# Expert passes of 29 double and 12 single entries instead of 38 double ones

### Which function is being tuned?

```python
xn = _layernorm(x)
x = x + attention(xn, ...) + ffn(xn, ...)      # attention: causal, linear, per sequence

# ffn, E = 8 experts, FF = 256, K = 2
gates = _sinkhorn((einsum('btd,ed->bte', x, router_w) + router_b) / temp)
topk_vals, topk_idx = jax.lax.top_k(gates, K)
topk_gates = topk_vals / (sum(topk_vals) + 1e-08)
g = relu(einsum('btd,edf->btef', x, wg))
p = einsum('btd,edf->btef', x, wp)
all_out = einsum('btef,efd->bted', g * p, wo)
expert_out = sum(take_along_axis(all_out, topk_idx) * topk_gates)
```

### Which lines change?

A pass has 29 entries of two tiles (256 tokens) and 12 of one tile (128 tokens); the first pass begins with the short ones, the second ends with them. A class is now padded to a multiple of 128 rows. Rows are loaded from a tile number that VectorE has put in a table and SyncE reads into a register for each entry. Short entries use the whole float32 up weights, loaded again into a tile of their own (two transfers of 1 MB near the end of the attention stage), in full-precision products of 128 columns. The tables take more operations on VectorE, in groups 3, 4, 5, 6, 8, 9 and 11. VectorE's half of a weight split comes one group later than ScalarE's. The DRAM tables have one more block of 256 rows to clear.

```diff
-    NE = NT // 2 + K - 1
+    NBLOCK = NT // 2 + K - 1
+    PAIRS = (NT - K + 1) // 2
+    SINGLES = NT + K - 1 - 2 * PAIRS
+    NE = PAIRS + SINGLES
...
+    def width(n):
+        return 1 + ((n % NE >= SINGLES) if n < NE else (n % NE < PAIRS))
+
+    def listed(n):
+        return (n + PAIRS) % NE if n < NE else n - NE
+
+    def tiles_before(n):
+        return sum(width(m) for m in range(n))
+
+    def pairs_before(n):
+        return sum(width(m) == 2 for m in range(n))
+
+    def gone_after(n):
+        return 16 * sum(width(m) for m in range(n % NB, n + 1, NB))
...
-            def load_row(n, source, target):
-                q = n % NB
+                         blank[:, 0:ROW_UP].unsqueeze(1).to_broadcast([P, 2 * (NBLOCK + 1), ROW_UP])).then_inc(upper_cleared, 16)
+
+            def load_row(n, source, columns):
+                q, tiles = n % NB, width(n)
                 if n >= NB:
-                    sp.wait_ge(row_out[q], 32 * turn_of(n - NB))
-                sp.dma_start(target, source).then_inc(row_in[q], 16)
-
-            for e in range(1, E):
-                if e < E - 1:
-                    sp.wait_ge(o_ready, FREED_BY[e] + 1)
-                else:
-                    sp.wait_ge(o_chunk, G)
+                    sp.wait_ge(row_out[q], gone_after(n - NB))
+                first = sp.value_load(row_tile[:, n // NE, listed(n):listed(n) + 1], min_val=0, max_val=2 * NBLOCK)
+                if NE <= n < NE + PAIRS:
+                    sp.wait_ge(landed, sp.value_load(need_no[:, n - NE:n - NE + 1], min_val=1, max_val=NE))
+                if n == NE + PAIRS:
+                    sp.wait_ge(landed, NE)
+                sp.dma_start(row[:, q, 0:tiles, 0:columns],
+                             source.rearrange("(t p) r -> p t r", p=P)[:, bass.ds(first, tiles), :]).then_inc(row_in[q], 16)
+
+            for e in range(1, E - 1):
+                sp.wait_ge(o_ready, FREED_BY[e] + 1)
                 load_expert(e)
+            sp.wait_ge(q_ready, NG)
+            sp.dma_start(w_whole[:, :, 0:FF], wg.rearrange("e p f -> p e f")).then_inc(whole_loaded, 16)
+            sp.dma_start(w_whole[:, :, FF:2 * FF], wp.rearrange("e p f -> p e f")).then_inc(whole_loaded, 16)
+            sp.wait_ge(o_chunk, G)
+            load_expert(E - 1)
+            sp.wait_ge(route_dve, TABLES_STEP)
             sp.wait_ge(scattered, 16 * NT)
-            for i in range(NE):
-                load_row(i, by_lower.rearrange("(t k p) r -> t p k r", k=2, p=P)[i], row[:, i % NB])
-            sp.wait_ge(route_dve, TABLES_STEP)
-            for i in range(NE):
-                sp.wait_ge(landed, sp.value_load(need_no[:, i:i + 1], min_val=1, max_val=NE))
-                load_row(NE + i, by_upper.rearrange("(t k p) r -> t p k r", k=2, p=P)[i],
-                         row[:, (NE + i) % NB, :, 0:ROW_UP])
+            for n in range(NE):
+                load_row(n, by_lower, ROW)
+            for n in range(NE, 2 * NE):
+                load_row(n, by_upper, ROW_UP)
...
                     act.wait_ge(u_up, n - 1)
-                act.activation(w_now[:, n % 2, :], w_split[:, bass.ds(number, 1), 0:4 * FF].rearrange("p a f -> p (a f)"),
-                               ACT.Copy).then_inc(w_copied, 1)
+                if width(n) == 1:
+                    act.activation(w_plain[:, n % 2, 0:2 * FF], w_whole[:, bass.ds(number, 1), :].rearrange("p a f -> p (a f)"),
+                                   ACT.Copy).then_inc(w_copied, 1)
+                else:
+                    act.activation(w_now[:, n % 2, :], w_split[:, bass.ds(number, 1), 0:4 * FF].rearrange("p a f -> p (a f)"),
+                                   ACT.Copy).then_inc(w_copied, 1)
 
...
-                act.wait_ge(g_up, n + 1)
                 if n >= 2:
                     act.wait_ge(h_done, n - 1)
-                act.activation(relu[:, n % 2], psum[:, 2 * (n % 2), :], ACT.Relu).then_inc(relu_done, 1)
-
+                if width(n) == 1:
+                    act.wait_ge(u_up, n + 1)
+                    act.activation(relu[:, n % 2, 0:FF], psum[:, 2 * (n % 2), 0:FF], ACT.Relu).then_inc(relu_done, 1)
+                else:
+                    act.wait_ge(g_up, n + 1)
+                    act.activation(relu[:, n % 2], psum[:, 2 * (n % 2), :], ACT.Relu).then_inc(relu_done, 1)
+
+            act.wait_ge(whole_loaded, 32)
...
+            def pair_bounds():
+                link(dve.tensor_scalar(pair_sum[:], class_sum[:], -float(P), None, ALU.add))
+                link(dve.tensor_scalar(pair_no[:], pair_sum[:], W.bit_length() - 1, None, ALU.arith_shift_right))
+                link(dve.tensor_copy(pairs_f[:], pair_no[:]))
+                link(dve.tensor_tensor(single_f[:], class_tilesf[:], pairs_f[:], ALU.subtract))
+                dve.wait_ge(pack_ready, PACK + 8)
+                step(dve.tensor_scalar(wide[:, 0], before_wide[:], pairs_f[:], None, ALU.mult))
+                link(dve.tensor_scalar(wide[:, 1], before_wide[:], single_f[:], None, ALU.mult))
+                assert chain[0] == WIDE_STEP, chain[0] - WIDE_STEP
+
+            def save_bounds():
+                dve.wait_ge(o_ready, EARLY + 1)
+                dve.wait_ge(route_pe, PE_WIDE)
+                link(dve.tensor_copy(bounds[:].rearrange("o w a k -> o (w a k)"), psum[0:1, 7, WIDE]))
...
+            def class_lengths():
+                step(dve.tensor_tensor(len_s[:], singles_to[:, :, 1:], singles_to[:, :, 0:K], ALU.subtract))
+                link(dve.tensor_tensor(blocks_before[:], pairs_to, singles_to, ALU.add))
+                step(dve.tensor_tensor(len_b[:], blocks_before[:, :, 1:], blocks_before[:, :, 0:K], ALU.subtract))
+                step(dve.scalar_tensor_tensor(single_from[:], pairs_to[:, :, K:K + 1].to_broadcast([1, 2, K + 1]), 2.0,
+                                              singles_to, ALU.mult, ALU.add))
+                link(dve.tensor_tensor(in_later, over_entries(pairs_to[:, :, 1:K], NE), over_classes(pair_at[:], K - 1),
+                                       ALU.is_le))
+                step(dve.tensor_scalar(pair_end[:], pairs_to[:, 0, 1:], float(PAIRS), None, ALU.min))
+                link(dve.tensor_tensor(pair_part, in_later, over_entries(len_s[:, :, 0:K - 1], NE), ALU.mult))
+
+            def pair_places():
+                step(dve.memset(entry_cls[:, :, NE:], 0.0))
+                step(dve.tensor_reduce(entry_cls[:, :, 0:NE], in_later, AX_X, ALU.add))
+                link(dve.tensor_reduce(pair_sum_s, pair_part, AX_X, ALU.add))
+                step(dve.tensor_tensor(pair_len[:], pair_end[:, 1:], pair_end[:, 0:K - 1], ALU.subtract))
+                link(dve.scalar_tensor_tensor(tile_f, pair_sum_s, 2.0, tile_at[:].unsqueeze(1).to_broadcast([1, 2, NE]),
+                                              ALU.mult, ALU.add))
+
+            def single_places():
+                link(dve.tensor_tensor(single_later, over_entries(single_from[:], SINGLES),
+                                       over_classes(tile_at[:, entry_singles], K + 1), ALU.is_le))
+                step(dve.tensor_reduce(single_cls, single_later[:, :, :, 1:K], AX_X, ALU.add))
+                link(dve.tensor_tensor(single_part, single_later[:, :, :, 1:K], over_entries(len_b[:, :, 1:], SINGLES),
+                                       ALU.mult))
+                link(dve.tensor_reduce(single_tile, single_part, AX_X, ALU.add))
+                link(dve.tensor_tensor(single_tile, single_tile, len_b[:, :, 0:1].to_broadcast([1, 2, SINGLES]), ALU.add))
+                step(dve.tensor_scalar(single_tile, single_tile, -1.0, 2.0, ALU.add, ALU.mult))
+                link(dve.tensor_tensor(single_cls, single_cls, entry_cls[:, :, entry_singles], ALU.subtract))
+                step(dve.tensor_tensor(change, single_cls, single_later[:, :, :, 0], ALU.mult))
+                link(dve.tensor_tensor(single_tile, single_tile, tile_f[:, :, entry_singles], ALU.subtract))
+
+            def choose_singles():
+                step(dve.tensor_tensor(entry_cls[:, :, entry_singles], entry_cls[:, :, entry_singles], change, ALU.add))
+                link(dve.tensor_tensor(single_tile, single_tile, single_later[:, :, :, 0], ALU.mult))
+                link(dve.tensor_tensor(tile_f[:, :, entry_singles], tile_f[:, :, entry_singles], single_tile, ALU.add))
+                link(dve.scalar_tensor_tensor(change, tile_f[:, :, entry_singles], -2.0 * NBLOCK, single_later[:, :, :, K],
+                                              ALU.add, ALU.mult))
+                link(dve.tensor_tensor(tile_f[:, :, entry_singles], tile_f[:, :, entry_singles], change, ALU.subtract))
+                step(dve.tensor_copy(row_tile[:], tile_f))
                 link(dve.tensor_scalar(entry_cls[:, 1, 0:NE], entry_cls[:, 1, 0:NE], 1.0, None, ALU.add))
-                dve.wait_ge(pack_ready, PACK)
+
+            def entry_numbers():
                 link(dve.tensor_tensor(shifted, entry_cls.rearrange("o a (r k) -> o (a r) k", k=PACK),
```

(109 more changed lines are left out.)

63 lines of the change are left out of this document (34 added, 29 removed).

### What does the profiler show before the change?

The page is one execution under the profiler, slowest core; times in us unless marked ns, Lnnn a source line. Parts: engine busy times, 40 slices in busy tenths (PEclk is TensorE's granted clock), DMA queues, the critical chain, the costliest instruction groups (busy, mean ns, idle before and its releaser), DMA issues.

```text
span 403.8 us, 8701 instructions
## 1 busy us (share of the span) xinstructions
PE 357.2 (88%) x2716; PEld 320.9 (79%) x2716; DVE 273.2 (68%) x705; ACT 247.7 (61%) x447; POOL 276.9 (69%) x368
## 2 busy tenths in 40 slices
PE   0599799799889989989999999999999999999940
PEld 0489478576776777775899999999899999999940
DVE  3988689977778777662567666666666666666630
ACT  1689644216656656542677777777587777777710
POOL 3587999637766546464177777777767777777772
PEclk9999999959999999999999999999999999999995
DMA  6999999953442313224766677666644555555200
GB/s 190 300 340 334 335 316 294 303 153 107 142 128 89 114 59 130 96 94 146 251 181 187 211 199 209 193 198 188 171 118 131 145 151 151 158 153 155 79 30 1
DMA packets 63613, 69.94 MB, mean 173 GB/s; under 512 B 6451, under 2 KB 58431, under 8 KB 63569
## 3 DMA queue, kind: packets, MB, share of 16 engines
q1 hardware_dynamic: 52960, 47.66, 43.4%
q0 software_dynamic: 9152, 21.19, 14.6%
q10 hardware_dynamic: 1456, 0.53, 0.6%
HBM read 28.03 MB, written 43.70 MB: 178 GB/s over the span
## 4 chain that ended last, share of the span: by engine, by line
PE 72%; DVE 10%; issue 4%; ACT 4%; DMA 3%; POOL 3%; ACTq 2%; POOLq 0%; DVEq 0%
PE psum L1480 16%; PE psum L1467 9%; PE psum L1469 9%; PE psum L1468 9%; PE psum L1453 4%; PE psum L1301 4%; PE psum L1359 4%; PE psum L1192 3%; PE psum L1245 2%; PE psum L1283 2%; DMA bias_row<-in_L_attn_gate_b 2%; PE psum L1286 2%; PE psum L1248 2%; PE psum L1367 2%; PE psum L1247 2%
## 5 line engine op out<-in xcount | busy, mean ns | idle before, releaser
L466 POOL DMA_INDIRECT by_upper<-row x76 | 74.9, 985 | 34.7 <-issue 17.7
L673 ACT ACTIVATE w_now<-w_split 128x1024 fp32r x76 | 80.3, 1059 | 25.7 <-PE psum L1469 23.5
L1467 PE MATMUL psum<-xT_high,w_now 128*128 128x256 f32 x304 | 92.0, 303 | 1.1 <-issue 0.8
L480 POOL DMA_INDIRECT out<-row x76 | 74.7, 983 | 24.9 <-issue 17.7
L458 POOL DMA_INDIRECT by_lower<-rows,slot_u x64 | 63.4, 990 | 40.0 <-DVE rows L872 23.1
L1469 PE MATMUL psum<-xT_high,w_now 128*128 128x256 f32 x304 | 85.7, 282 | 0.0
L1468 PE MATMUL psum<-xT_low,w_now 128*128 128x256 f32 x304 | 85.6, 281 | 0.0
L1129 DVE TENSOR_TENSOR hT<-relu,psum 128x512 f32<-128x512 f32 x76 | 52.3, 688 | 45.1 <-PE psum L1469 40.5
L1480 PE MATMUL psum<-w_expert,hT 128*128 x608 | 80.5, 275 | 0.5 <-issue 0.5
L1480 PEld LDWEIGHTS psum<-w_expert,hT 128*128 128x128 f32 x608 | 74.6, 192 | 0.8 <-issue 0.8
L686 ACT ACTIVATE relu<-psum 128x512 f32<-128x512 f32 x76 | 45.4, 598 | 24.0 <-PE psum L1469 24.0
(11 more groups left out here) (219 smaller groups left out, 605.3 us busy)
## 6 DMA issues: line engine op xcount, KB each, us to landing
by_lower<-blank SPq DMA_DIRECT2D x1, 9880.0 KB, 35.2
row<-by_lower SPq DMA_DIRECT2D x38, 260.0 KB, 3.9
by_upper<-blank SPq DMA_DIRECT2D x1, 9804.0 KB, 68.9
row<-by_upper SPq DMA_DIRECT2D x38, 258.0 KB, 3.1
rows<-in_L_attn_x SPq DMA_DIRECT2D x8, 512.0 KB, 8.2
by_upper<-row POOLq DMA_INDIRECT x76
out<-row POOLq DMA_INDIRECT x76
w_expert<-in_L_ffn_wg SPq DMA_DIRECT2D x8, 128.0 KB, 2.3
```

Source lines behind the costliest of these rows:

```text
L466: pool.indirect_dma_start(by_upper, bass.IndirectOffsetOnAxis(ap=row[:, q, k, SLOT_UP:SLOT_UP + 1].bitcast(U32), axis=0), row[:, q, k, 0:R ...
L480: pool.indirect_dma_start(out_rows, bass.IndirectOffsetOnAxis(ap=row[:, q, k, TOKEN:TOKEN + 1].bitcast(U32), axis=0), row[:, q, k, BASE], ...
L673: act.activation(w_now[:, n % 2, :], w_split[:, bass.ds(number, 1), 0:4 * FF].rearrange("p a f -> p (a f)"), ACT.Copy).then_inc(w_copied, 1)
L1467: pe.matmul(target, high, x_high, start=True, stop=False)
```

### What were the times without the change?

| what | value |
|---|---|
| median of 3 runs | 406.18 us (404.32 to 407.19) |
| profiled execution, its own time | 405.57 us |
| its span in the trace | 403.8 us |
| TensorE busy | 357.2 us (88%) |
| VectorE busy | 273.2 us (68%) |
| ScalarE busy | 247.7 us (61%) |
| GpSimd busy | 276.9 us (69%) |
| attention and routing end (last scatter's issue) | about 187 us |
| first row turned by TensorE in the expert passes | 192.5 us |
| TensorE busy from 280 to 390 us | 107.55 of 110 us, granted clock 1.00 |

### What happened to the run time?

Faster: a run takes 3.6% less time than it did.

| what | before | after |
|---|---|---|
| median | 405.37 us (403.95 to 407.19, 10 runs) | 390.03 us (388.59 to 393.78, 10 runs) |
| ratio | | 0.9639, 95% interval 0.9603 to 0.9676 |
| profiled execution, its own time | 405.57 us | 392.94 us |
| its span | 403.8 us | 391.2 us |
| TensorE busy | 357.2 us | 347.8 us |

The kernel became 15.3 us faster (405.37 - 390.03), where 9.7 had been forecast from 406.18 us; 390.03 lies 0.03 us inside the range of 390 to 403, and 6 of the 12 executions on record took less than 390 us.

What follows compares the result with a forecast made beforehand. The prediction took TensorE to bound both expert passes. Passes -9.6, trailing stores -2, attention stage -1, hand-over +1 and stalls +2 summed to -9.6 us, giving 396.5 us, between 390 and 403.

Steps and rivals of the forecast that it cites:

- In both expert passes TensorE sets the pace: Both expert passes: the second product of each entry begins 2.54 us after the previous entry's, with only TensorE's work between.
- Two passes save 9.6 us, by 29 x 2.54 + 12 x 1.5 instead of 38 x 2.54: Expert passes: each goes from 96.5 to 91.7 us of TensorE time, so two save 9.6 us.
- GpSimd's trailing saves 2 at the end: End of the second pass: twelve short entries let GpSimd's stores catch up with TensorE by about 2 us.
- A short entry costs 1.5 us of TensorE: Expert passes: six products of 0.22 us and one transposition of 0.19 make 1.5 us per one-tile entry.
- Moving VectorE's half of the split a group later gains up to 3.8 us, the table operations cost half of 5, net 1: Attention stage: six waits for ScalarE go, up to 3.8 us; table operations take some 5, half exposed; net gain about 1.
- Reading the tile number makes the hand-over to the first pass about 1 us longer: Before the first pass: the tile number is read only after the last scatter, lengthening the hand-over by about 1 us.
- I allow 2 us for stalls of the row loads by their register reads: Row loads: each now carries a register read of the tile number; 2 us allowed for stalls.
- The rival in which row loads fall to one per 2.5 us: Row loads: register reads hold each at 2.5 us, 24 short entries lose 24 us, giving 418.5 us; slower had chance 0.07.

### Why was the prediction right in direction and near the edge in size?

**The measured outcome and its main cause.** The prediction was 396.5 us, between 390 and 403. The kernel went from 405.37 to 390.03 us, ratio 0.9639 (0.9603 to 0.9676), 15.3 us less. The main cause is that GpSimd issues 12 stores fewer. Both expert passes of the kernel before, and the second of the changed one, are paced by GpSimd, which needs 1.288 us for each 128-row indirect store (0.98 us busy, 0.30 between two) and has no gap between the first and the last store of the second pass: 75 steps in 96.60 us before, 69 in 88.89 after. With six extra stores and no extra product the changed kernel took 399.05 us, 9.0 more, and its second pass of stores lasted 96.59 us again. With two thirds of the up products of the second pass left out, the kernel before took 403.86 us against 405.25, ratio 0.9972 (0.9936 to 1.0008); with them left out of both passes 405.32 against 405.01. Counted from first to last store, the passes did not move either: the second took 96.66 us against 96.60, and with the products left out of both the first took 97.08 against 97.11.

Stores are not all of it. With six stores of the second pass left out and all products kept, the kernel before took 401.27 us against 405.01, and the pass shrank by 4.3 us. The change takes away stores and TensorE's work together, and its second pass shrank by 7.7. So 4.3 of the 7.7 us come from the stores alone; the other 3.4 needed TensorE to have less to do as well, since it is only 1.5% the faster of the two.

The Trainium skill, page "Perfetto Trace Analysis", section "What 'DMA-bound' means", gives the issuing engine as one of the things on which a DMA-bound kernel can be bound, and says that the window profiled there is the making of descriptors, not the movement of data. The traces agree that the issuing engine was the bound: stores every 1.29 us while the 16 DMA engines were busy for 0.55 of the stretch with full products and 0.53 with reduced ones. What GpSimd does within a store's 0.98 us no run shows.

**"In both expert passes TensorE sets the pace": wrong.** This is the step that failed, and that the forecast held all the same is luck: TensorE's 2.54 us and GpSimd's 2.58 us per double entry lie so close that a sum over the wrong engine came out near. It rested on a chain of waits that ran through TensorE alone, 2.54 us per double entry (and TensorE was busy for all of the 65 us from 310 to 375). GpSimd's row in the same profile gave 2 x 1.29 = 2.58 us per double entry. The prediction had both numbers and gave the pass to the smaller one, since the chain did. The chain is followed back from the last instruction, and where two engines both ran without a gap, as here, it showed one of them. The lag showed the other: the last result (VectorE's sum for the last tile) was ready at 389.4 us, and the last store began 6.8 us later. After the change the lag is 2.3 us (382.7 and 384.96).

**"Two passes save 9.6 us, by 29 x 2.54 + 12 x 1.5 instead of 38 x 2.54, and GpSimd's trailing saves 2 at the end": the sum was near, the reasons not.** From the first store of the first pass to the last of the second the traces give 3.6 + 7.7 - 1.6 = 9.7 us, and 1.3 us more behind it, against 11.6 forecast. By the results that follow from TensorE's products the second pass shrank by 2.1 us only (from 388.82 - 296.33 to 382.35 - 291.96), not by 4.8: in its short entries TensorE waited three times, 0.60 to 0.65 us, for rows whose buffers had not been stored yet. By stores it shrank by 7.7, which is 6 x 1.288. In the first pass the same six stores gave 3.6 us, since its short entries come first: there TensorE gives a result every 1.5 us, slower than GpSimd could store, and GpSimd is idle up to 1.4 us between stores until it has caught up. Between the last store of the first pass and the first of the second the trace of after has 4.6 us, 1.6 more than that of before; GpSimd waits there for the landing of its last stores (3.59 us). Little of this can be put down to the change: with VectorE's half of the split moved alone, and with six stores left out in the second pass, the same boundary took 4.3 and 4.2 us. So the 3.0 us of the trace of before is low, and the passes may have saved up to 1.3 us more than the 9.7.

**"A short entry costs 1.5 us of TensorE": right.** Two follow each other at 198.29 and 199.83 us.

**"Moving VectorE's half of the split a group later gains up to 3.8 us, the table operations cost half of 5, net 1": net near, both terms dependent on each other.** From attention group 3 to group 15 the traces give 88.4 us before and 86.5 after, so 1.9 net. The later split alone makes it 84.2 and took the kernel to 401.79 us against 405.01 (3.5 less, 2.2 to 4.7), close to the 3.8. The tables then cost 2.3, close to the 2.5. What the prediction missed is that the two don't add up: with the new tables and the split back in ScalarE's group the stretch takes 95.5 us and the kernel 398.06 us, so the later split is worth 8.0 us in the changed kernel. Some of that goes with TensorE's granted clock, which was 0.88 in one stretch of 20 us there and 1.00 in the changed kernel; no run separates it from the waits.

**"Reading the tile number makes the hand-over to the first pass about 1 us longer": right in the chain, made up for later.** The register reads put 2.2 us between the last scatter's landing and the row load, the load of one tile is 0.8 us shorter (2.07 against 2.85), and the first row is turned 1.1 us later (193.57 against 192.47). But the first store of the pass comes 1.5 us sooner, since a short entry is through sooner.

**"I allow 2 us for stalls of the row loads by their register reads": not needed.** A register read takes 0.27 us (median of 82). The waits for row loads in the second pass, 1.9 us, were for stores to free the buffers. The rival in which row loads fall to one per 2.5 us had nothing behind it in the profile: the kernel before already read a number for each row load of its second pass.

**What is left of the 15.3 us.** The profiled executions differ by 12.6. The other 2.7 go together with the granted clock: in 13 executions of the kernel before its mean was 0.974 to 0.986, in 12 of the changed kernel 0.977 to 0.994, and the changed kernel took 391.99 to 393.78 us at 0.981 or less and 387.98 to 390.40 at 0.990 or more. The trace of before has one stretch of about 10 us at the lower level, at 79 to 90 us, that of after at 49 to 59 us. In the run with products left out of the second pass alone the clock was 1.00 over both places, and its attention stage, the same as before, ended 2.3 us sooner (last scatter at 184.8 against 187.1 us). So one such stretch costs about what is left. Why the changed kernel gets the better mean more often is open; no experiment isolates it.

### What carries over to other kernels?

Where two engines run side by side without a gap, take each one's time per unit of work from its own timeline and let the larger set the pace, however small the difference; the chain of waits showed only one here. When the two lie as close as 2.58 and 2.54 us, relief for one of them is soon used up: six stores fewer were worth 4.3 us of the pass alone, and 7.7 together with less work for TensorE. How far the last store lags behind the last result tells which it is, and an experiment that thins one engine's work and leaves the other's settles it at once. When table work is put into a software pipeline, look first whether an engine already waits there for another one: moving that wait a stage away was worth 3.5 us alone and 8.0 us together with the new work.

### What did the runs show of the hardware that I had not expected?

- Leaving out two thirds of TensorE's up products, 19 busy us in a stretch of 65, moved the time by 1.4 us (interval from 2.6 less to 0.3 more).
- In the passes an indirect store of 128 rows took GpSimd 1.288 us whatever its rows held: the last five stores of the changed kernel moved 0.08 MB together, since most of their rows are padding, and stand as far apart as full ones. Over a whole second pass the distance is 1.288 or 1.289 us in every trace but that with six stores fewer (92.27 us for 69 steps), where TensorE was the slower of the two.
- After two waits of 2.2 and 2.7 us in the attention stage, with the split put back in ScalarE's group, TensorE's granted clock fell to 0.50, and over 20 us it was 0.88; four products took 2.07 us right behind the second wait and at most 1.16 us at a granted clock of 1.00. From 310 to 375 us the clock stayed at 1.00 with the products left out of the second pass alone (TensorE busy for 45.8 of 65 us), and was 0.94 with them left out of both (49.2 of 65 us, part of it at the lower level).
